# A linear-attention block with a quantised feed-forward on eight cores: eight tiles through K ahead of V, and each tile normalised right behind its own statistics

## The chip, the cores and the metric

The kernel runs on the 8 cores of one Trainium2 chip, one sequence of the batch on each core, with no traffic between the cores. The metric is the device time of the slowest core in microseconds (us).

## What is computed

Per sequence x has 4096 tokens of 1024 numbers. The block is

```python
h = layernorm(x)
q, k, v = split(h @ W_qkv.T)             # 16 heads of 64
q = exp(-0.5 * q**2);  k = exp(-0.5 * k**2)
kv    = einsum('nd,ne->de', k, v)        # per head, over all 4096 tokens
k_sum = k.sum(over tokens)
z = 1 / (q . k_sum + 1e-6)
x = x + (q @ kv * z) @ W_proj.T + b_proj
h = layernorm(x)
x = x + fp6_blocks(h) @ fp6_blocks(W_ffn).T + b_ffn
```

where fp6_blocks rounds blocks of 32 numbers to a 6-bit grid with one scale per block. No query can be finished before kv holds all tokens, so the kernel has two phases.

## The kernel before, in words

Each core works on 32 tiles of 128 tokens. Phase 1 goes over all tiles. A tile of x is loaded into one of four slots of `xr`. VectorE takes its statistics (`stats1`: two BATCH_NORM_STATS2, L465 and L466, and an aggregate, L468), ScalarE makes `rstd` (`rstd1`, L590 and L592, an Ln and an Exp), and VectorE normalises into one of four slots of `ln_tm` (`norm1`, L477, which raises `nrm`). The normalised tile is transposed into `lnT`: tiles 0 to 4 on TensorE (`tr_ln`, L277) with an eviction by ScalarE (`evict_ln`, L596), tiles 5 and up by a DMA transpose that SyncE issues (L232, semaphores `ltr`). Then TensorE makes K and V in groups of eight matmuls of 512 columns (`kv_group`, L291): a group is one half h of one tile n, and groups rotate through four PSUM buffers, `mm0`, `mm1` and the two halves of `att`. ScalarE evicts a K group with a Square and an Exp (`k_half`, L606 and L610) into `kt`, VectorE a V group with a copy (`v_evict`, L484) into `vt`. `kv_acc` (L300) adds the tile's K'V to sums that stay in PSUM; it raises `kvm`.

Every engine's order is written out by hand, and engines meet at semaphores. The start differs from the rest, since the weights have yet to come. `HEAD` = 4 tiles go together: first the first half of K's inner products for each of them, then the second, then K's other half, then both halves of V for the four tiles, and then the sums. From tile HEAD on, TensorE does K, K, the sum of the tile before, V, V for each tile. For the head the orders are:

- GpSimd's queue (POOL): x of tile 1, a quarter of the K weights, x 2, a quarter, x 3, the other half of the K weights, then behind `nrm` 1 x 4 and half of V's weights, behind `nrm` 2 x 5 and the other half of V's (L692 to L705). These loads turn f32 into bf16 on the way, except for x.
- SyncE's queue (SP): x 0, and in a loop over n from 2, behind `nrm` n+1: the transpose of tile n if n > HEAD, the load of tile n+4, and at every third n a load of a piece of the feed-forward weights, at another a transpose of one.
- VectorE: statistics of tile n+1 ahead of normalising tile n, up to tile 5, then the V evictions.
- ScalarE: `rstd` of tiles 0 to 5 with the evictions of transposes 0 to 3 between, and only then the evictions of K.

Phase 2 (queries, their denominator, projection, residual, layernorm, quantisation, feed-forward) is not touched by the change; it uses `wq`, whose four loads POOL issues behind `nrm` 11, 13, 15 and 17.

Of the kernel before, what the change touches and what calls it, by code (L numbers as in the profile page):

```python
# [16 lines left out]
NTOK = 4096  # L17
NT = NTOK // 128
NST = NT // 4
HEAD = 4  # L20


def build_nc():
# [63 lines left out]
    cst = sem("cst")  # L87
    iot = sem("iot")
    xld = [sem("xld%d" % i) for i in range(8)]
    xlp = [sem("xlp%d" % i) for i in range(1, 6)]  # L90
# [51 lines left out]


    def x1_loaded(n):
        return 16 * sum(m not in (1, 2, 3, 4, 5) for m in range(n % 4, n + 1, 4))

    def x_loaded(n):
        first = x1_loaded(NT - 4 + n % 8) if n % 8 < 4 else 0
# [5 lines left out]
    def xdT(n):  # L154
        return ln_tm[:, (n % 3) * D:(n % 3 + 1) * D]

    def kts(n):
        return kt[:, (n % 4) * D:(n % 4 + 1) * D]

    def vts(n):  # L160
        return vt[:, (n % 4) * 1040:(n % 4 + 1) * 1040]
# [26 lines left out]
        return lnT[:, c * NTOK + n * 128:c * NTOK + (n + 1) * 128]  # L188

    def ln_moved(n):  # L190
        return 16 * ((n - HEAD - 1) // 4 + 1)

    def w_cols(w, c, o, width=512):
        return w[:, c * D + o:c * D + o + width]
# [3 lines left out]
        return w[:, 4096 * h + 512 * c:4096 * h + 512 * (c + 1)]  # L198


    groups = [(k, h, n) for k in "kv" for h in range(2) for n in range(HEAD)]
    groups += [(k, h, n) for n in range(HEAD, NT) for k in "kv" for h in range(2)]
    group_no = {g: i for i, g in enumerate(groups)}

# [2 lines left out]


    WF0, WFS = 8, 3
    uses = [("x", n) for n in range(HEAD + 1)]  # L210
    uses.append(("kv", 0))
    use_no = {u: i for i, u in enumerate(uses)}

# [4 lines left out]
    def sync_program(e):  # L218
# [7 lines left out]
                in_=xds(j)).then_inc(wtr[j % 2], 16)  # L226

        load(0, xs1(0), 0)
        for n in range(2, NT):
            e.wait_ge(nrm, n + 1)  # L230
            if n > HEAD:
                e.dma_start_transpose(  # L232
                    out=lnT[:].rearrange("p (c i) -> p c i", c=8)[:, :, 128 * n:128 * (n + 1)],
                    in_=lns(n)).then_inc(ltr[n % 4], 16)
            if n + 4 < NT:
                load(n + 4, xs1(n + 4), n % 4)
            else:
                load(n - 28, xs2(n - 28), n % 4)
            j, r = divmod(n - 5, 3)
            if r == 0 and 0 <= j < 8:  # L240
                if j >= 2:
                    e.wait_ge(wfq, j - 1)
                e.dma_start(out=l2s(j), in_=wf_d[128 * j:128 * (j + 1), :]).then_inc(wf_s[j % 2], 16)
            j, r = divmod(n - 10, 3)
            if r == 0 and 0 <= j < 8:
                wd_transpose(j)
# [25 lines left out]
    def tensor_program(e):  # L272
# [97 lines left out]

        e.wait_ge(cst, 1)
        tr_ln(0)
        for n in range(HEAD):
            if n + 1 < HEAD:
                tr_ln(n + 1)
            if n == 0:
                e.wait_ge(wk_s[0], 16)
            e.wait_ge(tev, n + 1)
            kv_group("k", 0, n, range(4))
        e.wait_ge(wk_s[1], 16)  # L380
        for n in range(HEAD):
            kv_group("k", 0, n, range(4, 8))
        e.wait_ge(wk_s[2], 16)
        for n in range(HEAD):
            kv_group("k", 1, n)
        tr_ln(HEAD)
        e.wait_ge(wv_s[0], 16)
        for n in range(HEAD):
            kv_group("v", 0, n)
        e.wait_ge(wv_s[1], 16)  # L390
        for n in range(HEAD):
            kv_group("v", 1, n)
        for n in range(HEAD - 1):
            kv_acc(n)
        for n in range(HEAD, NT):
            if n == HEAD:
                e.wait_ge(tev, use_no[("x", n)] + 1)
            else:
                e.wait_ge(ltr[n % 4], ln_moved(n))
            kv_group("k", 0, n)  # L400
            kv_group("k", 1, n)
            kv_acc(n - 1)
            kv_group("v", 0, n)
            kv_group("v", 1, n)
# [41 lines left out]
    def vector_program(e):  # L446
# [11 lines left out]

        def stats1(n):
            q = n % 4  # L460
            if 1 <= n <= 5:
                e.wait_ge(xlp[n - 1], 16)
            else:
                e.wait_ge(xld[q], x1_loaded(n))
            e.bn_stats(bns(n, 0), xs1(n)[:, 0:512])  # L465
            e.bn_stats(bns(n, 1), xs1(n)[:, 512:1024])  # L466
            e.drain()  # L467
            e.bn_aggr(mv[:, 2 * q:2 * q + 2], bn(n)).then_inc(st1, 1)  # L468

        def norm1(n):  # L470
            q = n % 4
            e.wait_ge(rst, n + 1)
            if 4 <= n <= HEAD + 4:
                e.wait_ge(ttr, use_no[("x", n - 4)] + 1)
            elif n > HEAD + 4:
# [24 lines left out]
            e.tensor_tensor(blk(dst), blk(y8[:]), s6[:].broadcast_to([128, 32, 32]),  # L500
                            ALU.mult).then_inc(done, 1)

        for n in range(7):
            stats1(n)
            if 1 <= n:
                norm1(n - 1)
        for h in range(2):
            for n in range(HEAD):
                v_evict(h, n)
        for n in range(HEAD, NT):  # L510
            v_evict(0, n)
# [74 lines left out]
    def scalar_program(e):  # L586
# [15 lines left out]
        def k_half(h, n):  # L602
            i = group_no[("k", h, n)]
            k = count("k", i) - 1
            e.wait_ge(kmm, k + 1)
            e.activation(sqs(k), mm[i % 4], AF.Square).then_inc(ksq, 1)  # L606
            e.drain()
            if h == 0 and n >= 4:
                e.wait_ge(kvm, n - 3)
            e.activation(kts(n)[:, 512 * h:512 * (h + 1)], sqs(k), AF.Exp, scale=-0.5).then_inc(kex, 1)  # L610

        def q_exp(i):
# [31 lines left out]
                         scale=rstd[:, q:q + 1]).then_inc(nr2, 1)  # L644

        e.wait_ge(cst, 1)
        for n in range(6):
            rstd1(n)
            if 1 <= n <= HEAD:
                evict_ln(n - 1)  # L650
        for h in range(2):
            for n in range(HEAD):
                k_half(h, n)
        evict_ln(HEAD)
        for n in range(HEAD, NT):
            if n + 2 < NT:
                rstd1(n + 2)
# [27 lines left out]
    def gpsimd_program(e):  # L685
# [24 lines left out]
        for i in range(4):  # L710
# [68 lines left out]
```

## Time and profile before

| | us |
|---|---|
| three runs: median | 658.51 |
| lowest, highest | 657.71, 658.87 |
| the profiled execution | 654.65 |
| its span on the slowest core, core 7 | 653.1 |
| spans of the eight cores | 644.0 to 653.1 |
| TensorE busy in the span | 602.5 (92%) |
| VectorE, ScalarE, GpSimd busy | 388.6, 368.6, 159.8 |
| mean granted TensorE clock on core 7 | 0.986 |

The profile is of one execution on its slowest core; its times count from that core's first instruction. TensorE is PE, VectorE DVE, ScalarE ACT, GpSimd POOL, SyncE SP. A PE row's duration includes its pipeline, so consecutive rows overlap a little. Bytes in rows of DMAs that turn f32 into bf16 are counted at the bf16 end.

### The profile page before, as it was taken

The numbers are of one execution on the slowest core, as the hardware profiler recorded it, in microseconds if no ns is written. First come the engines' busy times: TensorE is split into PE (matmuls) and PEld (weight loads), VectorE is DVE, ScalarE is ACT, GpSimd is POOL, SyncE is SP. The second block draws the span as 40 slices with busy tenths as digits, with TensorE's granted clock in tenths as the row PEclk, the third lists the DMA queues.
The fourth block names the chain that finished last, engine by engine and source line by source line (L and its number), as shares of the span: only waits on it lengthen the run. The fifth ranks groups of instructions, "written<-read, shape, count | busy, mean of one in ns | idle before, by whom it ended". The sixth has DMA issues, their size and how long they took to land.

```text
span 653.1 us, 10955 instructions; the slowest of 8 cores (644.0 to 653.1 us)
## 1 busy us (share of the span) xinstructions
PE 602.5 (92%) x3520; PEld 334.0 (51%) x3520; DVE 388.6 (60%) x585; ACT 368.6 (56%) x687; POOL 159.8 (24%) x87
## 2 busy tenths in 40 slices
PE   1479999989999999988899999999999999999875
PEld 0235444434444444465566565656565656565532
DVE  4223346646557756454757575757575757575784
ACT  2241333323433334368878787878787878787740
POOL 3000000000000000023252525252525252535250
PEclk9889999989999999999999999999999999999998
DMA  8991378985777765223032535252525252524133
GB/s 170 212 207 39 56 142 134 202 178 107 200 178 167 155 149 142 65 66 129 18 124 86 162 82 161 82 161 83 162 80 163 81 162 82 162 81 129 51 96 130
DMA packets 87945, 82.26 MB, mean 126 GB/s; under 512 B 72656, under 2 KB 72656, under 8 KB 87504
## 3 DMA queue, kind: packets, MB, share of 16 engines
q1 hardware_dynamic: 85296, 70.53, 39.1%
q0 software_dynamic: 2592, 11.01, 10.0%
q8 instruction: 30, 0.49, 0.3%
q14 instruction: 27, 0.22, 0.1%
HBM read 55.57 MB, written 16.78 MB: 111 GB/s over the span
## 4 chain that ended last, share of the span: by engine, by line
PE 81%; DMA 8%; DVE 4%; issue 2%; ACT 1%; DVEq 1%; ACTq 1%; SPq 0%; POOL 0%; POOLq 0%
PE ffp L366 16%; PE att L353 16%; PE mm L315 16%; PE mm L291 15%; PE att L291 14%; DMA xr<-x 5%; DMA lnT<-ln_tm 2%; PE kvp L327 2%; PE ffp L300 1%; DMA ln_tm<-xdb 1%; DVE y L498 1%; DVE xdb L500 1%; DVEq L493 1%; DVEq L467 1%; DVE tr L492 1%
## 5 line engine op out<-in xcount | busy, mean ns | idle before, releaser
L353 PE MATMUL att<-wk_sb,wv_sb 128*128 128x512 bf16 x512 | 120.9, 379 | 3.4 <-DVE wv_sb L549 3.4
L721 POOL TENSOR_TENSOR xr<-xr,kt 128x1024 f32<-128x1024 f32 x32 | 75.3, 2355 | 198.5 <-DVE wv_sb L549 190.4
L366 PE MATMUL ffp<-wd_sb,ln_tm 128*128 128x512 bf16 x512 | 117.0, 382 | 7.3 <-DMA ln_tm<-xdb 5.8
L291 PE MATMUL mm<-wk_sb,lnT 128*128 128x512 bf16 x480 | 113.8, 391 | 7.8 <-DMA lnT<-ln_tm 4.2
L315 PE MATMUL mm<-lnT,wq_sb 128*128 128x256 bf16 x1024 | 117.2, 273 | 0.0
L315 PEld LDWEIGHTS mm<-lnT,wq_sb 128*128 128x128 bf16 x1024 | 100.1, 98 | 17.6
L291 PE MATMUL att<-wv_sb,lnT 128*128 128x512 bf16 x480 | 108.4, 379 | 0.0
L562 DVE SCALAR_TENSOR_TENSOR xr<-att,xr 128x1024 f32<-128x1024 f32 x32 | 39.2, 1225 | 105.3 <-PE att L353 105.3
L484 DVE CAST vt<-att 128x512 bf16<-128x512 f32 x60 | 41.4, 690 | 90.1 <-PE att L291 90.1
L717 POOL TENSOR_TENSOR xr<-xr,kt 128x1024 f32<-128x1024 f32 x32 | 75.5, 2364 | 76.4 <-DMA kt<-bffn 76.4
L590 ACT ACTIVATE lv<-mv,eps 128x1 f32<-128x1 f32 x32 | 9.4, 294 | 130.4 <-DVE mv L468 130.4
L366 PEld LDWEIGHTS ffp<-wd_sb,ln_tm 128*128 128x128 bf16 x512 | 50.1, 98 | 63.6 <-issue 10.8
L291 PEld LDWEIGHTS mm<-wk_sb,lnT 128*128 128x128 bf16 x480 | 47.7, 100 | 68.4 <-issue 16.6
L353 PEld LDWEIGHTS att<-wk_sb,wv_sb 128*128 128x128 bf16 x512 | 49.9, 98 | 51.6 <-issue 4.9
L291 PEld LDWEIGHTS att<-wv_sb,lnT 128*128 128x128 bf16 x480 | 45.8, 98 | 50.0
L622 ACT ACTIVATE vt<-kvp,eps 128x512 f32<-128x512 f32 x64 | 44.0, 687 | 32.1 <-PE kvp L327 31.9
L606 ACT ACTIVATE sqb<-mm 128x512 f32<-128x512 f32 x60 | 34.9, 582 | 27.9 <-PE mm L291 27.9
L614 ACT ACTIVATE sqb<-mm 128x512 f32<-128x512 f32 x64 | 38.1, 595 | 16.7 <-PE mm L315 16.7
L626 ACT ACTIVATE vt<-vt 128x512 bf16<-128x512 f32 x64 | 40.3, 630 | 9.1 <-issue 0.8
L610 ACT ACTIVATE kt<-sqb 128x512 bf16<-128x512 f32 x64 | 40.3, 630 | 7.0 <-issue 0.4
L618 ACT ACTIVATE wv_sb<-sqb 128x512 bf16<-128x512 f32 x64 | 40.3, 630 | 6.0
L569 DVE TENSOR_TENSOR xr<-ffp,xr 128x1024 f32<-128x1024 f32 x32 | 39.0, 1219 | 6.4 <-PE ffp L366 6.4
(77 smaller groups left out, 553.8 us busy)
## 6 DMA issues: line engine op xcount, KB each, us to landing
xr<-x SPq DMA_DIRECT2D x59, 512.0 KB, 4.3
out<-xr SPq DMA_DIRECT2D x32, 512.0 KB, 2.9
l<-wf SPq DMA_DIRECT2D x8, 512.0 KB, 7.2
xr<-x POOLq DMA_DIRECT2D x5, 512.0 KB, 14.3
wv_sb<-wv POOLq DMA_DIRECT2D x2, 1024.0 KB, 25.9
wq_sb<-wq POOLq DMA_DIRECT2D x4, 512.0 KB, 8.8
xr<-wp POOLq DMA_DIRECT2D x4, 512.0 KB, 7.1
wk_sb<-wk POOLq DMA_DIRECT2D x2, 512.0 KB, 11.4
```

Source lines behind the costliest of these rows:

```text
L291: m = e.matmul(mm[i % 4], lnT_tile(c, n), w_half(w, c, h), start=(c == 0), stop=(c == 7))
L315: m = e.matmul(mm[i % 2][:, 256 * j:256 * (j + 1)], w_cols(wq, c, 128 * (2 * p + j), 128), lnT[:, c * NTOK + st * 256:c * NTOK + (st + 1) ...
L353: m = e.matmul(mm[2 + g], qs(4 * st + c // 2)[:, o:o + 128], w_half(wk, c, g), start=(c == 0), stop=(c == 7))
L366: m = e.matmul(kvp[g], xdT(n)[:, 128 * c:128 * (c + 1)], w_cols(wd, c, 512 * g), start=(c == 0), stop=(c == 7))
L484: e.tensor_copy(vts(n)[:, 520 * h:520 * (h + 1)].rearrange("p (b k) -> p b k", k=130)[:, :, 0:128], mm[group_no[("v", h, n)] % 4].rearrang ...
L562: e.scalar_tensor_tensor(x, att[:], 1.0, x, ALU.mult, ALU.add, accum_out=rsum[:, q:q + 1]).then_inc(rs1, 1)
L610: e.activation(kts(n)[:, 512 * h:512 * (h + 1)], sqs(k), AF.Exp, scale=-0.5).then_inc(kex, 1)
L618: e.activation(qs(i), sqs(i), AF.Exp, scale=-0.5).then_inc(qex, 1)
L622: e.activation(lnz(i), kvp[2], AF.Ln, bias=eps6[:]).then_inc(zln, 1)
L626: e.activation(zb(i), lnz(i), AF.Exp, scale=-1.0).then_inc(zex, 1)
L717: e.tensor_tensor(xs2(n), xs2(n), bp_bc, ALU.add).then_inc(xb, 1)
L721: e.tensor_tensor(xs2(n), xs2(n), bf_bc, ALU.add).then_inc(xf, 1)
```

## The change

`HEAD` becomes 8. The first four tiles (`FIRST`) keep their order through K. Then tiles 4 to 7 go through K, half by half, ahead of every V group; tile 4 is transposed by TensorE, tiles 5 to 7 by DMA as before (`PET` = 5). V follows for the first four tiles, then for tiles 4 to 7, with the sums between. K of tiles 4 to 7 is kept in the memory of `wq`, which is free until its third and fourth load; the third load also waits for the sums of eight tiles.

x of tiles 4 to 7 is loaded by POOL's queue (before: 4 and 5 there, 6 and 7 by SP's), each behind the `nrm` that frees its slot, and all of them ahead of the V weights. SP's first load behind x 0 is now that of tile 8. The loads of the feed-forward weights start at n = 8, not 5. VectorE normalises a tile right behind its statistics, all through the head; the statistics of tiles 8, 9 and 10 and the normalising of 8 and 9 stand among the V evictions. ScalarE takes `rstd` and the transpose's eviction of a tile together, and `rstd` of tiles 4 and up among the K evictions.

```diff
-HEAD = 4
+HEAD = 8
+FIRST = 4
+PET = 5
...
     def kts(n):
+        if FIRST <= n < HEAD:
+            return wq[:, n * D:(n + 1) * D]
         return kt[:, (n % 4) * D:(n % 4 + 1) * D]
+
+    def kt_free(n):
+        return n - 7 if n < HEAD + 4 else n - 3
...
-    groups = [(k, h, n) for k in "kv" for h in range(2) for n in range(HEAD)]
+    groups = [("k", h, n) for h in range(2) for n in range(FIRST)]
+    groups += [("k", h, n) for n in range(FIRST, HEAD) for h in range(2)]
+    groups += [("v", h, n) for h in range(2) for n in range(FIRST)]
+    groups += [("v", h, n) for n in range(FIRST, HEAD) for h in range(2)]
     groups += [(k, h, n) for n in range(HEAD, NT) for k in "kv" for h in range(2)]
...
-        for n in range(2, NT):
+        for n in range(4, NT):
             e.wait_ge(nrm, n + 1)
-            if n > HEAD:
+            if n >= PET:
                 e.dma_start_transpose(
...
-            j, r = divmod(n - 5, 3)
+            j, r = divmod(n - 8, 3)
...
-        tr_ln(HEAD)
-        e.wait_ge(wv_s[0], 16)
-        for n in range(HEAD):
-            kv_group("v", 0, n)
-        e.wait_ge(wv_s[1], 16)
-        for n in range(HEAD):
-            kv_group("v", 1, n)
-        for n in range(HEAD - 1):
-            kv_acc(n)
-        for n in range(HEAD, NT):
-            if n == HEAD:
-                e.wait_ge(tev, use_no[("x", n)] + 1)
+        tr_ln(FIRST)
+        for n in range(FIRST, HEAD):
+            if n < PET:
+                e.wait_ge(tev, n + 1)
             else:
                 e.wait_ge(ltr[n % 4], ln_moved(n))
+            kv_group("k", 0, n)
+            kv_group("k", 1, n)
+        for h in range(2):
+            e.wait_ge(wv_s[h], 16)
+            for n in range(FIRST):
+                kv_group("v", h, n)
+        for n in range(FIRST - 1):
+            kv_acc(n)
+        for n in range(FIRST, HEAD):
+            kv_group("v", 0, n)
+            kv_acc(n - 1)
+            kv_group("v", 1, n)
+        for n in range(HEAD, NT):
+            e.wait_ge(ltr[n % 4], ln_moved(n))
...
-        for n in range(7):
+        for n in range(HEAD):
             stats1(n)
-            if 1 <= n:
-                norm1(n - 1)
+            norm1(n)
         for h in range(2):
-            for n in range(HEAD):
+            for n in range(FIRST):
                 v_evict(h, n)
+            stats1(HEAD + h)
+            norm1(HEAD + h)
+        for n in range(FIRST, HEAD):
+            v_evict(0, n)
+            v_evict(1, n)
+        stats1(HEAD + 2)
...
-        for n in range(6):
+        for n in range(FIRST):
             rstd1(n)
-            if 1 <= n <= HEAD:
-                evict_ln(n - 1)
-        for h in range(2):
-            for n in range(HEAD):
-                k_half(h, n)
-        evict_ln(HEAD)
+            evict_ln(n)
+        for n in range(FIRST):
+            k_half(0, n)
+        k_half(1, 0)
+        rstd1(4)
+        k_half(1, 1)
+        k_half(1, 2)
+        rstd1(5)
+        k_half(1, 3)
+        evict_ln(4)
+        for n in range(FIRST, HEAD):
+            if n + 2 < HEAD:
+                rstd1(n + 2)
+            k_half(0, n)
+            k_half(1, n)
+        rstd1(HEAD)
+        rstd1(HEAD + 1)
...
         def load_x(n):
+            if n >= 4:
+                e.wait_ge(nrm, n - 3)
...
-        e.wait_ge(nrm, 1)
-        load_x(4)
-        e.dma_start(out=wv[:, 0:4096], in_=wv_d[:, 0, :]).then_inc(wv_s[0], 16)
-        e.wait_ge(nrm, 2)
-        load_x(5)
-        e.dma_start(out=wv[:, 4096:8192], in_=wv_d[:, 1, :]).then_inc(wv_s[1], 16)
+        for n in range(FIRST, HEAD):
+            load_x(n)
+        for h in range(2):
+            e.dma_start(out=wv[:, 4096 * h:4096 * (h + 1)], in_=wv_d[:, h, :]).then_inc(wv_s[h], 16)
         for i in range(4):
             e.wait_ge(nrm, 11 + 2 * i)
+            if i == 2:
+                e.wait_ge(kvm, HEAD)
```

Two places show what moves. First TensorE at the start of phase 1, behind the second K half of the first four tiles (`wk_sb` are K's weights, `wv_sb` V's, `mm` and `att` the PSUM buffers, x16 two groups of eight). Before:

```order
L291 MATMUL mm<-wk_sb,lnT 128x512 x16
L291 MATMUL att<-wk_sb,lnT 128x512 x16
L277 MATMUL tr<-ident,ln_tm 128x128 x8
L291 MATMUL mm<-wv_sb,lnT 128x512 x16
L291 MATMUL att<-wv_sb,lnT 128x512 x16
L291 MATMUL mm<-wv_sb,lnT 128x512 x16
L291 MATMUL att<-wv_sb,lnT 128x512 x16
```

and now:

```order
L303 MATMUL mm<-wk_sb,lnT 128x512 x16
L303 MATMUL att<-wk_sb,lnT 128x512 x16
L289 MATMUL tr<-ident,ln_tm 128x128 x8
L303 MATMUL mm<-wk_sb,lnT 128x512 x16
L303 MATMUL att<-wk_sb,lnT 128x512 x16
L303 MATMUL mm<-wk_sb,lnT 128x512 x16
L303 MATMUL att<-wk_sb,lnT 128x512 x16
L303 MATMUL mm<-wv_sb,lnT 128x512 x16
L303 MATMUL att<-wv_sb,lnT 128x512 x16
L303 MATMUL mm<-wv_sb,lnT 128x512 x16
L303 MATMUL att<-wv_sb,lnT 128x512 x16
```

Eight K groups of tiles 4 to 7 now stand between the transpose of tile 4 and the first V group. Second the start of SP's queue, with what each instruction waits for (`xr` is x, `l` the feed-forward weights). Before:

```order
L220 DMA xr<-x 128x1024
L220 DMA xr<-x 128x1024 [waits nrm] x3
L232 DMA_TRANSPOSE lnT<-ln_tm 128x8x128 [waits nrm]
L220 DMA xr<-x 128x1024
L243 DMA l<-wf 128x1024
```

and now:

```order
L232 DMA xr<-x 128x1024
L232 DMA xr<-x 128x1024 [waits nrm]
L244 DMA_TRANSPOSE lnT<-ln_tm 128x8x128 [waits nrm]
L232 DMA xr<-x 128x1024
L244 DMA_TRANSPOSE lnT<-ln_tm 128x8x128 [waits nrm]
L232 DMA xr<-x 128x1024
L244 DMA_TRANSPOSE lnT<-ln_tm 128x8x128 [waits nrm]
```

Two of the three loads ahead of the first transpose have gone to POOL's queue, the remaining one is that of tile 8, and the first load of feed-forward weights comes three transposes later.

## Rows read from the trace of the kernel before

**Rows 1.** The page: the chain that ended last, shares of the span by engine

```profile
PE 81%; DMA 8%; DVE 4%; issue 2%; ACT 1%; DVEq 1%; ACTq 1%; SPq 0%; POOL 0%; POOLq 0%
```

**Rows 2.** TensorE's waits over the span: us in total, times, longest

```profile
PE mm L291 <- DMA lnT<-ln_tm: 4.2, 3, 2.1
```

**Rows 3.** Timeline of TensorE, 0 to 70: start us, us, idle before

```profile
30.60 3.50 PE L291 MATMUL att<-wk_sb,lnT 128*128 128x512 bf16 x8
...
40.99 5.13 PE L291 MATMUL mm<-wk_sb,lnT 128*128 128x512 bf16 x16 [3.44 <-ACT sqb L606]
...
60.22 3.62 PE L291 MATMUL att<-wv_sb,lnT 128*128 128x512 bf16 x16
63.67 0.51 PE L300 MATMUL ffp<-vt,kt 128*128 128x129 bf16 x6
```

**Rows 4.** Timeline of VectorE, 18 to 40

```profile
18.32 0.69 DVE L465 BATCH_NORM_STATS2 bn<-xr 128x6 f32<-128x512 f32 x1 [2.90 <-DMA xr<-x]
...
27.26 0.69 DVE L465 BATCH_NORM_STATS2 bn<-xr 128x6 f32<-128x512 f32 x1 [6.66 <-DMA xr<-x]
...
28.74 0.79 DVE L477 TENSOR_SCALAR ln_tm<-xr,mv,rstd 128x1024 bf16<-128x1024 f32 x1
38.13 0.69 DVE L465 BATCH_NORM_STATS2 bn<-xr 128x6 f32<-128x512 f32 x1 [8.60 <-DMA xr<-x]
```

**Rows 5.** Timeline of ScalarE, 39 to 42

```profile
39.79 0.29 ACT L590 ACTIVATE lv<-mv,eps 128x1 f32<-128x1 f32 x1 [7.87 <-DVE mv L468]
...
40.27 0.58 ACT L606 ACTIVATE sqb<-mm 128x512 f32<-128x512 f32 x1
...
41.46 0.58 ACT L606 ACTIVATE sqb<-mm 128x512 f32<-128x512 f32 x1
```

**Rows 6.** Timeline of POOL: issue of the last K and the last V weights

```profile
4.40 0.57 POOL L699 DMA_DIRECT2D wk_sb<-wk  x1
...
16.50 0.55 POOL L705 DMA_DIRECT2D wv_sb<-wv  x1
```

**Rows 7.** DMA issues in short windows at 4.4, 16.5, 20.7, 42.8, 44.5: last number us to landing

```profile
wk_sb<-wk POOLq DMA_DIRECT2D x1, 1024.0 KB, 20.9
...
wv_sb<-wv POOLq DMA_DIRECT2D x1, 1024.0 KB, 28.0
...
xr<-x SPq DMA_DIRECT2D x1, 512.0 KB, 14.7
...
lnT<-ln_tm SPq DMA_TRANSPOSE x1, 4.6
...
xr<-x SPq DMA_DIRECT2D x1, 512.0 KB, 6.9
```

**Rows 8.** Timeline of SP's queue, 36 to 60

```profile
42.80 1.65 SPq L232 DMA_TRANSPOSE lnT<-ln_tm  x1
44.51 0.54 SPq L220 DMA_DIRECT2D xr<-x  x1
```

**Rows 9.** DMA queues, 18.3 to 44.5: packets, MB, share of 16 engines (q0 POOL's, q1 SP's)

```profile
q0 software_dynamic: 695, 3.99, 83.2%
q1 hardware_dynamic: 451, 1.46, 17.0%
```

**Rows 10.** DMA queues, 20.6 to 35.3

```profile
q0 software_dynamic: 468, 2.47, 85.8%
q1 hardware_dynamic: 186, 0.70, 13.8%
```

**Rows 11.** DMA in 80 to 87.2 (one transpose, one load) and, last row, 131 to 136

```profile
q1 hardware_dynamic: 1200, 0.79, 60.4%
...
lnT<-ln_tm SPq DMA_TRANSPOSE x1, 3.1
...
lnT<-ln_tm SPq DMA_TRANSPOSE x1, 9.0
```

**Rows 12.** Windows of core 7, 42 to 44: window, busy of PE, PEld, DVE, ACT, POOL, PEclk, DMA

```profile
42.00:44.00 2.00, 2.00 (x6) 0.66 (x5) 0.73 (x1) 1.84 (x5) 0.00 (x0) 0.50 0.82 172
```

More of the change, by code:

```diff
@@ L89, in build_nc @@
     xld = [sem("xld%d" % i) for i in range(8)]
-    xlp = [sem("xlp%d" % i) for i in range(1, 6)]
+    xlp = [sem("xlp%d" % i) for i in range(1, HEAD)]
     wk_s = [sem("wk0_s"), sem("wk1_s"), sem("wk2_s")]
@@ L144, in x1_loaded @@
     def x1_loaded(n):
-        return 16 * sum(m not in (1, 2, 3, 4, 5) for m in range(n % 4, n + 1, 4))
+        return 16 * sum(not 1 <= m < HEAD for m in range(n % 4, n + 1, 4))
     def x_loaded(n):
@@ L190, in ln_moved @@
     def ln_moved(n):
-        return 16 * ((n - HEAD - 1) // 4 + 1)
+        return 16 * ((n - PET) // 4 + 1)
     def w_cols(w, c, o, width=512):
@@ L209, in build_nc @@
     WF0, WFS = 8, 3
-    uses = [("x", n) for n in range(HEAD + 1)]
+    uses = [("x", n) for n in range(PET)]
     uses.append(("kv", 0))
@@ L372, in tensor_program @@
         tr_ln(0)
-        for n in range(HEAD):
-            if n + 1 < HEAD:
+        for n in range(FIRST):
+            if n + 1 < FIRST:
                 tr_ln(n + 1)
@@ L380, in tensor_program @@
         e.wait_ge(wk_s[1], 16)
-        for n in range(HEAD):
+        for n in range(FIRST):
             kv_group("k", 0, n, range(4, 8))
         e.wait_ge(wk_s[2], 16)
-        for n in range(HEAD):
+        for n in range(FIRST):
             kv_group("k", 1, n)
-        tr_ln(HEAD)
-        e.wait_ge(wv_s[0], 16)
-        for n in range(HEAD):
-            kv_group("v", 0, n)
-        e.wait_ge(wv_s[1], 16)
-        for n in range(HEAD):
-            kv_group("v", 1, n)
-        for n in range(HEAD - 1):
-            kv_acc(n)
-        for n in range(HEAD, NT):
-            if n == HEAD:
-                e.wait_ge(tev, use_no[("x", n)] + 1)
+        tr_ln(FIRST)
+        for n in range(FIRST, HEAD):
+            if n < PET:
+                e.wait_ge(tev, n + 1)
             else:
                 e.wait_ge(ltr[n % 4], ln_moved(n))
+            kv_group("k", 0, n)
[12 more added lines that the diff above has]
+            e.wait_ge(ltr[n % 4], ln_moved(n))
             kv_group("k", 0, n)
@@ L460, in stats1 @@
             q = n % 4
-            if 1 <= n <= 5:
+            if 1 <= n < HEAD:
                 e.wait_ge(xlp[n - 1], 16)
@@ L472, in norm1 @@
             e.wait_ge(rst, n + 1)
-            if 4 <= n <= HEAD + 4:
+            if 4 <= n < PET + 4:
                 e.wait_ge(ttr, use_no[("x", n - 4)] + 1)
-            elif n > HEAD + 4:
+            elif n >= PET + 4:
                 e.wait_ge(ltr[n % 4], ln_moved(n - 4))
@@ L501, in quant @@
                             ALU.mult).then_inc(done, 1)
-        for n in range(7):
+        for n in range(HEAD):
             stats1(n)
-            if 1 <= n:
-                norm1(n - 1)
+            norm1(n)
         for h in range(2):
-            for n in range(HEAD):
+            for n in range(FIRST):
                 v_evict(h, n)
+            stats1(HEAD + h)
[4 more added lines that the diff above has]
+        stats1(HEAD + 2)
         for n in range(HEAD, NT):
@@ L607, in k_half @@
             e.drain()
-            if h == 0 and n >= 4:
-                e.wait_ge(kvm, n - 3)
+            if h == 0 and n >= HEAD:
+                e.wait_ge(kvm, kt_free(n))
             e.activation(kts(n)[:, 512 * h:512 * (h + 1)], sqs(k), AF.Exp, scale=-0.5).then_inc(kex, 1)
@@ L646, in scalar_program @@
         e.wait_ge(cst, 1)
-        for n in range(6):
+        for n in range(FIRST):
             rstd1(n)
-            if 1 <= n <= HEAD:
-                evict_ln(n - 1)
-        for h in range(2):
-            for n in range(HEAD):
-                k_half(h, n)
-        evict_ln(HEAD)
+            evict_ln(n)
+        for n in range(FIRST):
+            k_half(0, n)
[13 more added lines that the diff above has]
+        rstd1(HEAD + 1)
         for n in range(HEAD, NT):
```

## The prediction

> **What bounds the kernel now.** I read the page's chain first: 81% of the span is TensorE [rows 1]. So the time falls only where TensorE idles or runs at its half clock, and the change touches nothing behind the first 100 us but the order of a few loads. The list of TensorE's waits has 4.2 us for late transposes of later tiles [rows 2], which this change does not aim at. The timeline of TensorE shows the rest: at 30.60 eight matmuls take 3.50 us, at 40.99 it starts again after 3.44 us idle and sixteen take 5.13 us, and from then on it does not stop: sixteen in 3.62 us, starts 3.45 us apart (60.22 to 63.67) [rows 3]. The last V group of the first four tiles ends at 60.22 + 3.62 = 63.84. By then 16 groups (8 of K, 8 of V) are done. The change's whole worth is when the first 16 groups are done afterwards, since the work behind them is the same.
>
> Why so late? VectorE has tile 3 at 18.32 but normalises it only at 28.74, behind the statistics of tile 4 at 27.26; and it has tile 5 only at 38.13, having idled 8.60 us for its load [rows 4]. ScalarE takes its first K eviction at 40.27, because the `rstd` of tile 5, from 39.79 on, stands ahead of it; one eviction then follows the other by 1.19 us [rows 5]. The third view is the DMAs. The last K weights leave at 4.40, the last V weights at 16.50 [rows 6] and land 20.9 and 28.0 us later, at 25.3 and 44.5; a load of x on SP's queue, with POOL's queue full, needed 14.7 us [rows 7]. The transpose of tile 5 left at 42.80 and landed 4.6 us later, at 47.4; the load behind it left at 44.51 and needed 6.9 us [rows 7, 8]. From 18.3 to 44.5 the two queues together fill the 16 engines: 83.2 + 17.0% [rows 9]. That is what the sum hangs on.
>
> **What is gained early.** Tile 3 arrives at 18.32 in either kernel. Statistics 1.5 us (27.26 to 28.74), `rstd` 0.5 (39.79 to 40.27) with a little for the hand-overs, normalising 0.8 give 21.5 instead of 29.5 [rows 4, 5]. TensorE then works without a gap: at half clock for about 4 us as at 30.60 [rows 3], the first K half of four tiles done by about 29.2, the second (weights at 25.3) four groups of 1.73 us later, 36.1. ScalarE's evictions run from 26.6 at 1.19 us [rows 5] with two `rstd` among them; tile 4 is normalised at 34.1, tile 5 at 37.1, tile 4's transpose is evicted at 38.3. K of tile 4 ends at 38.3 + 3.5 = 41.9: ten groups, where the kernel before had four.
>
> **What it then waits for.** Tiles 5, 6 and 7 are transposed by DMA on SP's queue, issued at about 37.2, 40.2 and 44.7 (each behind its `rstd`, which stands behind K evictions of ScalarE). Each has a load of x ahead of it: tile 8's leaves at 34.1. POOL's queue is then full of V weights. The kernel before has no transpose that starts well inside that load, so I bound it. From below: 4.6 us [rows 7]. From above: nothing on SP's queue gets through until the V weights are in. I take the upper end, by this account. A load of x costs 1.4 us of all 16 engines: 13.8% of 14.7 us for 186 packets, 128 of them a load [rows 10]. A transpose costs 3.0 us: 60.4% of 7.2 us is 4.35 for one and one load, less 1.4 [rows 11]. From 18.3 POOL's queue holds what it held before, 83.2% of 26.2 = 21.8 us [rows 9], and now tiles 6 and 7, 2.8 more: 24.6. It runs alone until 34.1, so 8.8 us are left. With 86% of the engines, the share it had beside SP's loads [rows 10], these end at 34.1 + 10.2 = 44.3, and SP's queue has in that time moved 1.4 us: just tile 8's load. Then the transpose of tile 5: 44.3 + 3.0 = 47.3. The kernel before had the same bytes through by 47.4, so I take **47.4**; the reordering moves no byte ahead of the limit.
>
> TensorE idles 41.9 to 47.4 and restarts at the half clock, 1.2 of 2.4 GHz: the granted clock was 0.50 from 42 to 44 after the smaller gap of 3.44 [rows 12], and sixteen took 5.13 in place of 3.62, 1.5 more [rows 3]. So tile 5 runs from 47.4 for 3.45 + 1.5 to 52.4, tile 6 to 55.8 (its transpose is in 4.35 us after the first, at 51.8), tile 7 waits for its own at 47.4 + 8.7 = 56.1 and ends at 59.7. Against 63.84 that is **4.1 us**. Had no transpose been late, K would end at 52.9 (worked out under A below), 10.9 us earlier; more than half of that is lost to the queue.
>
> **The other edits.** Two loads moved from SP's queue to POOL's: counted above. Wait of POOL for `nrm` 2, 3, 4 ahead of tiles 5, 6, 7: they come at 14, 18 and 21.5, when the queue still holds the last K weights until 25.3, so nothing; without that cover the V weights would slip by as much as the wait. V weights at 44.3 are needed at 59.7: free. K of tiles 4 to 7 in `wq`'s memory: no instruction more; the third load of `wq` waits for the sums of eight tiles, long done at its `nrm`. Statistics and normalising of tiles 8 and 9 between V evictions: 3 us each on VectorE; they delay an eviction of a group whose PSUM buffer is wanted three groups (5 us) later: nothing, and if VectorE had more queued there, TensorE would wait for the V eviction. FFN weight loads start three tiles later at the same places of the loop, and the last falls at tile 29: between 0 and one more late transpose, 2.1 us at most by the longest one of [rows 2]. I take 0, for the wait stays of the same kind. The rule of order on all other tiles is unchanged, so the 4.2 us stay.
>
> **Sum.** The profiled execution took 654.65 us, 653.1 of them span. It lies 3.9 below the median of three runs, 658.51. Less 4.1 it gives 650.5; for the median I say **654.4 us**.
>
> **Rivals.** (A) *The transposes get through beside the V weights.* For it: beside loads of Wq one landed in 9.0 us [rows 11], and 4.6 is the lower end. With 9.0 they land at 46.2, 49.2 and 53.7: K ends at 58.2, gain 5.6. With 4.6 each is in before it is wanted, the last at 49.3: K ends at 52.9, gain 10.9. Time 647.6 to 652.9, say 651. Against it: by the code a row of V weights is 16 KB of source and one of Wq 4, and x needed 14.7 us beside rows of 16. The Trainium skill ("DMA: Bandwidth & Descriptors", section "Queues, rings and completion order") has an engine change queues after each packet, and a packet can hold a run of descriptors. By that rule the 67 small pieces that a transpose has on each engine (1072 over 16) would need few turns, which is this rival, and the sum would be nearer 651 than 654.4; the trace supports it only in part, since 468 packets of POOL's queue went beside 186 of SP's. Chance 0.20.
>
> (B) *The gain is eaten up:* small pieces beside V weights slow the whole, the weights end near 47.5, tile 5 lands at 50.5, K ends at 62.8: 1 us gained, 657.4. For it: the engines are full and 1072 pieces are added to them. Against: the total was the same before. That K of tiles 5 to 7 does not lie beside the arrival of the V weights at all, so that the change does only a quarter of what it says, is part of my forecast; here the quarter is lost too. Chance 0.15.
>
> (C) *Slower: loads and transposes of SP's queue go one after the other.* The load behind the transpose landed at 51.4, 4.0 us after it [rows 7, 8]; a transpose alone takes 3.1 [rows 11]. If a pair costs 7.1 and not 4.35, tile 7 lands at 47.4 + 14.2 = 61.6, K ends at 65.2, 1.4 later than 63.84: 659.9. It decides from a landing of tile 7 after 60.2. Against: the engines were 60.4% busy over a pair, not full. Chance 0.09.
>
> (D) My forecast, 2 to 5.5 us gained, 653.0 to 656.5: 0.56.
>
> **How the numbers follow.** About 0.2%, 1.3 us, is what a measurement of this kernel can tell from no change. Faster: D and A, 0.76. Same: B, 0.15. Slower: C, 0.09. The range runs from the middle of A, 649.5 (a gain of 9), to just short of C, 659.3; outside lie the best end of A (0.06), most of C, and little else.
>
> **What will show it.** Right: tile 3 normalised by 22; first K eviction by 27; TensorE waits at `ltr` of tile 5 for some 5 us ending near 47.4, and at half clock after; V weights land near 44 to 46; the last K of tile 7 ends near 59.7 (the sixteenth group ended at 63.84 [rows 3]); from there both do the same work at the same pace. Wrong: if the wait for tile 5 is under 2 us (A), if V weights land after 47 (B), if the largest wait is at tile 7 (C), or if the waits for transposes of later tiles grow above 4.2 us.

## The result and the profile after

Over the runs of the first comparison the change took 648.78 us (median of four) against 658.51; the ratio is 0.988, 95% interval 0.983 to 0.993, that is 4.7 to 11.2 us less. In some executions, whatever the kernel, the cores of one die show a lower granted clock (0.81 to 0.83 in one of r11) and take longer; such slow ones, here 683.93 us of the kernel before, are left out of every ratio. Timed again beside the kernel before on one chip (r1 below) the ratio was 0.990, 0.987 to 0.993, about 6.6 us. The forecast was 654.4, 4.1 us less: the sign is right, the size was put too small, and the median lies 0.7 us under the low end of the range, 649.5; the ratio times 658.51 is 650.5, inside it. The profiled execution took 649.53 us, its span 648.0 on core 6, 5.1 less than the 654.65 and 653.1 of before.

TensorE's timeline of the change at its start (start us, us, idle before and what ended it):

```profile
23.36 3.40 PE L303 MATMUL att<-wk_sb,lnT 128*128 128x512 bf16 x8
...
30.23 3.62 PE L303 MATMUL mm<-wk_sb,lnT 128*128 128x512 bf16 x16
33.68 3.62 PE L303 MATMUL att<-wk_sb,lnT 128*128 128x512 bf16 x16
...
39.93 5.30 PE L303 MATMUL mm<-wk_sb,lnT 128*128 128x512 bf16 x16 [2.19 <-ACT lnT L619]
47.33 5.30 PE L303 MATMUL att<-wk_sb,lnT 128*128 128x512 bf16 x16 [2.10 <-DMA lnT<-ln_tm]
52.47 3.62 PE L303 MATMUL mm<-wk_sb,lnT 128*128 128x512 bf16 x16
55.92 3.62 PE L303 MATMUL att<-wk_sb,lnT 128*128 128x512 bf16 x16
59.38 3.62 PE L303 MATMUL mm<-wv_sb,lnT 128*128 128x512 bf16 x16
```

This answers to [rows 3]. The sixteenth group ends at 55.92 + 3.62 = 59.54 (forecast 59.7, before 63.84), and tile 5 starts at 47.33 (forecast 47.4). One thing in between is new: tile 4 waited 2.19 us for its eviction and then ran at the half clock, 5.30 us, so the wait for tile 5 shows as 2.1 us and not as the 5 forecast; the landing is the same. It is nearly the same on all eight cores: the transpose of tile 5 was issued between 37.0 and 39.0 us and landed between 46.6 and 47.6, so the later it was issued, the less time it took (7.8 to 10.6 us).

VectorE and ScalarE, answering to [rows 4] and [rows 5]: tile 3's statistics and its normalising, then ScalarE's first K eviction.

```profile
19.52 0.69 DVE L483 BATCH_NORM_STATS2 bn<-xr 128x6 f32<-128x512 f32 x1 [2.23 <-DMA xr<-x]
...
21.85 0.81 DVE L495 TENSOR_SCALAR ln_tm<-xr,mv,rstd 128x1024 bf16<-128x1024 f32 x1 [0.77 <-ACT rstd L615]
```

```profile
27.90 0.60 ACT L629 ACTIVATE sqb<-mm 128x512 f32<-128x512 f32 x1 [3.25 <-PE mm L303]
```

The eviction now waits for TensorE, where before TensorE waited for it. Both that normalising and this eviction came 0.7 to 0.9 us later than the forecast's signs (tile 3 was to be normalised by 22 and was at 22.66, the eviction was to come by 27): x of tile 3 arrived at 19.52 on this core and not at 18.32. On the mean core it arrived at 18.7, before at 18.3. SP's queue, answering to [rows 8], and the landings, to [rows 7], in windows at 23.7 and 24.2 (first half of V's weights, then both together), 35.5 (load of tile 8) and 39.0 (transpose of tile 5):

```profile
35.52 0.33 SPq L232 DMA_DIRECT2D xr<-x  x1
39.03 3.28 SPq L244 DMA_TRANSPOSE lnT<-ln_tm  x1
42.37 1.36 SPq L232 DMA_DIRECT2D xr<-x  x1
43.83 2.19 SPq L244 DMA_TRANSPOSE lnT<-ln_tm  x1
46.07 0.57 SPq L232 DMA_DIRECT2D xr<-x  x1
48.15 1.24 SPq L244 DMA_TRANSPOSE lnT<-ln_tm  x1
```

```profile
wv_sb<-wv POOLq DMA_DIRECT2D x1, 1024.0 KB, 14.4
...
wv_sb<-wv POOLq DMA_DIRECT2D x2, 1024.0 KB, 17.8
...
xr<-x SPq DMA_DIRECT2D x1, 512.0 KB, 10.4
...
lnT<-ln_tm SPq DMA_TRANSPOSE x1, 8.1
```

The mean of both V halves is 17.8, so the second, issued at 24.3, took 21.2 and was in at 45.5; the load of tile 8 at 45.9; the transpose at 39.03 + 8.1 = 47.1. Those of tiles 6 and 7 landed 5.6 and 4.9 us after their issue, at 49.4 and 53.0, before TensorE wanted them; the forecast had 51.8 and 56.1. The issue of tile 5's transpose alone held SP for 3.28 us, against 1.65 in [rows 8].

TensorE's waits over the span, answering to [rows 2] (the second row is the wait for tile 5 above):

```profile
PE mm L303 <- DMA lnT<-ln_tm: 2.8, 2, 2.5
...
PE att L303 <- DMA lnT<-ln_tm: 2.1, 1, 2.1
```

One core is a poor witness for such waits. Over the eight cores, those behind 64 us are 1.76 us on the mean core before (0.5 to 4.2) and 0.9 in the change. The first query group of phase 2 starts at 273.5 us on the mean core before and at 268.1 in the change; that number, called the start of phase 2 below, holds all that phase 1 gains. Phase 2 is the same work at the same pace.

### The profile page after: what moved, and what is told of

Read it like the earlier page. It is cut to its first block, busy times and chain, and to the rows that moved or that the text cites. A ratio compares the mean times of both kernels' runs of the same rounds, so it can differ in the third digit from the quotient of the medians.

```text
span 648.0 us, 10952 instructions; the slowest of 8 cores (639.5 to 648.0 us)
## 1 busy us (share of the span) xinstructions
PE 605.3 (93%) x3520; PEld 334.7 (52%) x3520; DVE 389.5 (60%) x585; ACT 368.6 (57%) x687; POOL 161.1 (25%) x89
## 4 chain that ended last, share of the span: by engine, by line
PE 84%; DMA 6%; DVE 3%; ACT 2%; issue 2%; ACTq 1%; DVEq 1%; POOL 0%; SPq 0%; POOLq 0%
PE att L365 16%; PE att L303 16%; PE ffp L378 16%; PE mm L327 16%; PE mm L303 15%; DMA lnT<-ln_tm 3%; DMA xr<-x 2%; PE kvp L339 2%; PE ffp L312 2%; DVE y L516 1%; DVE tr L510 1%; ACTq L630 1%; DVEq L511 1%; PE kvp L312 1%; DVE xr L592 1%
## 5 line engine op out<-in xcount | busy, mean ns | idle before, releaser
L378 PE MATMUL ffp<-wd_sb,ln_tm 128*128 128x512 bf16 x512 | 118.7, 386 | 6.7 <-DMA ln_tm<-xdb 5.2
L303 PE MATMUL mm<-wk_sb,lnT 128*128 128x512 bf16 x448 | 106.7, 393 | 5.0 <-DMA lnT<-ln_tm 2.8
L303 PE MATMUL att<-wv_sb,lnT 128*128 128x512 bf16 x448 | 101.5, 379 | 0.0
L502 DVE CAST vt<-att 128x512 bf16<-128x512 f32 x56 | 38.6, 690 | 74.1 <-PE att L303 74.1
L303 PEld LDWEIGHTS mm<-wk_sb,lnT 128*128 128x128 bf16 x448 | 44.9, 101 | 61.3 <-issue 12.2
L303 PEld LDWEIGHTS att<-wv_sb,lnT 128*128 128x128 bf16 x448 | 42.8, 98 | 46.7
L637 ACT ACTIVATE sqb<-mm 128x512 f32<-128x512 f32 x64 | 38.1, 595 | 16.8 <-PE mm L327 16.7
L649 ACT ACTIVATE vt<-vt 128x512 bf16<-128x512 f32 x64 | 40.3, 630 | 8.9 <-issue 0.4
L641 ACT ACTIVATE wv_sb<-sqb 128x512 bf16<-128x512 f32 x64 | 40.3, 630 | 6.0
L629 ACT ACTIVATE sqb<-mm 128x512 f32<-128x512 f32 x56 | 32.6, 583 | 19.3 <-PE mm L303 19.3
L666 ACT ACTIVATE l<-xr,nb,rstd 128x1024 f32<-128x1024 f32 x32 | 39.7, 1240 | 2.2
## 6 DMA issues: line engine op xcount, KB each, us to landing
xr<-x POOLq DMA_DIRECT2D x7, 512.0 KB, 12.5
wv_sb<-wv POOLq DMA_DIRECT2D x2, 1024.0 KB, 17.8
```

The lines of the kernel that those rows point to most:

```text
L303: m = e.matmul(mm[i % 4], lnT_tile(c, n), w_half(w, c, h), start=(c == 0), stop=(c == 7))
L378: m = e.matmul(kvp[g], xdT(n)[:, 128 * c:128 * (c + 1)], w_cols(wd, c, 512 * g), start=(c == 0), stop=(c == 7))
L641: e.activation(qs(i), sqs(i), AF.Exp, scale=-0.5).then_inc(qex, 1)
L649: e.activation(zb(i), lnz(i), AF.Exp, scale=-1.0).then_inc(zex, 1)
L666: e.activation(l2s(n), xs2(n), AF.Identity, bias=nb[:, q:q + 1], scale=rstd[:, q:q + 1]).then_inc(nr2, 1)
```

## The experiments

Each comparison ran on one chip with the kernel before beside it (medians 653.7 to 654.8 us there); us less are the ratio times that median. The start of phase 2 is the mean over the eight cores of the one profiled execution; it scatters by about 1 us between executions (in r11 the first sums already come 1.3 us earlier than before, at 61.9 and not 63.2, though its edit touches nothing that TensorE needs until then).

| run | ratio to before (95%) | us less | start of phase 2 |
|---|---|---|---|
| r1_change_again | 0.990 (0.987 to 0.993) | 6.6 | 266.7 |
| r2_norm_alone | 0.986 (0.983 to 0.990) | 9.0 | 262.9 |
| r3_order_alone | 0.997 (0.995 to 1.000) | 1.7 | 270.3 |
| r4_te_transposes | 0.993 (0.990 to 0.996) | 4.6 | 264.8 |
| r5_dve_alone | 1.001 (0.997 to 1.005) | -0.7 | 273.9 |
| r6_act_alone | 0.994 (0.990 to 0.997) | 4.2 | 268.6 |
| r7_wv_held | 0.985 (0.980 to 0.990) | 9.8 | 263.8 |
| r8_wv_rows | 0.993 (0.989 to 0.998) | 4.3 | 267.9 |
| r9_k4_between | 0.985 (0.983 to 0.986) | 10.1 | 261.3 |
| r10_tr_first | 0.989 (0.987 to 0.992) | 6.9 | 264.6 |
| r11_wf_late | 0.997 (0.995 to 0.999) | 1.9 | 270.5 |
| r12_combined | 0.982 (0.978 to 0.985) | 12.1 | 260.5 |

**The change again.**

> The change as it is, timed five times against the kernel before on one chip. My theory, that all of the gain lies in the start (4.3 us on the profiled cores, 63.84 to 59.54 for the first sixteen groups) with about 1 us from fewer late transposes behind it, gives 652.5 to 654.5 us beside 658.5. The rival, that the change also shortens something behind the start, gives 648 to 650, as the median of the first four runs.

6.6 us, between the two; the interval, 4.5 to 8.7, leaves out neither of them. More than the start gives is likely, and r11 shows a part of it.

**The orders of VectorE and ScalarE alone**, with four tiles ahead and the old loads:

```diff
-        for n in range(7):
+        for n in range(6):
             stats1(n)
-            if 1 <= n:
-                norm1(n - 1)
+            norm1(n)
+        stats1(6)
...
-        for n in range(6):
+        for n in range(HEAD):
             rstd1(n)
-            if 1 <= n <= HEAD:
-                evict_ln(n - 1)
-        for h in range(2):
-            for n in range(HEAD):
-                k_half(h, n)
+            evict_ln(n)
+        for n in range(HEAD):
+            k_half(0, n)
+        k_half(1, 0)
+        rstd1(4)
+        for n in range(1, HEAD):
+            k_half(1, n)
         evict_ln(HEAD)
+        rstd1(5)
```

> Four tiles through K as before and the loads as before; only the order on VectorE and ScalarE is changed: each tile is normalised behind its own statistics, and the rstd of tiles 4 and 5 no longer stands ahead of the K evictions. If the order of the tiles is what gains, this alone gains 2 us or less. My theory is that TensorE was held by those two orders and by the arrival of the weights alone: first half of V's weights in at 35.2, second at 44.5, so V's second half runs from 44.5 and the first sixteen groups end near 51.5, 12 us before the 63.84 of before and 8 before the 59.5 of the change: 646 to 648 us.

It took 9.0 us off, more than the whole change by its median (the intervals overlap), and the trace shows why. TensorE of r2_norm_alone, core 0:

```profile
32.64 3.62 PE L291 MATMUL att<-wk_sb,lnT 128*128 128x512 bf16 x16
...
36.76 3.40 PE L291 MATMUL mm<-wv_sb,lnT 128*128 128x512 bf16 x15
39.99 3.62 PE L291 MATMUL att<-wv_sb,lnT 128*128 128x512 bf16 x16
44.92 3.61 PE L291 MATMUL mm<-wv_sb,lnT 128*128 128x512 bf16 x16 [1.31 <-DMA wv_sb<-wv]
48.37 3.62 PE L291 MATMUL att<-wv_sb,lnT 128*128 128x512 bf16 x15
```

V follows K without a gap, waits 1.31 us for its second half, and the sixteenth group ends at 52.0, as forecast within half a microsecond, 7.5 us before that of the change. The start is as the theory has it. The whole is not: 646 to 648 beside 658.5 meant 10.5 to 12.5 us less, and 9.0 (interval 6.8 to 11.2) came. On cores 1, 3, 4 and 5 TensorE also waits 0.8 to 2.2 us for a V eviction of VectorE, and the waits for late transposes are 2.2 us on the mean core, not fewer than before.

**The eight tiles with the old order of normalising**, each tile behind the next one's statistics. This is an edit of the change: ScalarE's new order and all loads stay.

```diff
         for n in range(HEAD):
             stats1(n)
-            norm1(n)
+            if 1 <= n:
+                norm1(n - 1)
+        norm1(HEAD - 1)
```

> The change with each tile normalised behind the statistics of the next one, as before; the eight tiles through K, the loads and ScalarE's order stay. My theory: tile 3 is then normalised near 29.5 and not 21.9, the K groups move back by 7 us, into the time that TensorE waited for the transpose of tile 5; that one is late by the queue and not by its norm, so the time rises by 0 to 2 us over the change. The rival, that normalising early is most of the gain, gives 4 to 7 us more than the change.

1.7 us under before, 4.9 over the change: the rival held and my account did not. TensorE, core 3:

```profile
29.02 1.01 PE L289 MATMUL tr<-ident,ln_tm 128*128 128x128 bf16 x8 [4.95 <-DVE ln_tm L495]
...
45.62 3.61 PE L303 MATMUL mm<-wk_sb,lnT 128*128 128x512 bf16 x16 [2.12 <-ACT lnT L621]
51.40 5.30 PE L303 MATMUL att<-wk_sb,lnT 128*128 128x512 bf16 x16 [2.17 <-DMA lnT<-ln_tm]
```

The 7 us of delay did not all go into the wait for tile 5, as that wait is only 2 to 5 us long, and the transposes moved back too. Late normalising holds more than its own tile: POOL's loads of tiles 4 to 7 wait for `nrm`, and the V weights behind them left at 29 to 30 us and not at 22 to 24, so POOL's queue was full for longer, and the transpose of tile 5 landed at 48.7 to 52.0 over the eight cores. Of the two parts, then, the order of normalising is the one that gains. That the eight tiles, with the loads that come with them, take some of it away is what the medians say, 9.0 without them and 6.6 with them; these intervals overlap, but phase 2 also starts 3.8 us earlier in r2 than in r1.

**Which engine's order?** The two halves of r2's diff, each alone.

> The kernel before with VectorE's order alone changed: each tile normalised behind its own statistics. ScalarE still makes rstd of tiles 4 and 5 ahead of its first K eviction. Theory: ScalarE's order is what held TensorE, so its first K eviction stays near 40.3 and the time is the same as before within 1 us. The rival, that VectorE's order alone carries the gain of r2_norm_alone, gives 8 to 10 us less than before.

> The kernel before with ScalarE's order alone changed: rstd of tiles 4 and 5 behind the K evictions. Tile 3 is still normalised behind the statistics of tile 4, near 29.5. Theory: K's first half ends near 37, then nothing waits: K ends near 44, V near 58, the first sums start near 57.5 in place of 63.2: 5 to 6 us less than before, so that both orders are needed for the 10 of r2_norm_alone. The rival, that each gives half by itself, gives 5 us here too, but then r5_dve_alone gives 5 as well.

VectorE's order alone gained nothing (-0.7, interval around 0), ScalarE's alone 4.2, both 9.0. Both forecasts of the theory hold to 1.5 us (5 to 6 was said for ScalarE's). TensorE of r6, core 1, still gets tile 3 late, but then goes on without a wait:

```profile
29.55 1.01 PE L277 MATMUL tr<-ident,ln_tm 128*128 128x128 bf16 x8 [7.24 <-DVE ln_tm L477]
...
36.83 3.62 PE L291 MATMUL mm<-wk_sb,lnT 128*128 128x512 bf16 x16
```

VectorE, then TensorE, of r5, core 6, where tile 3 is normalised at 21.09 and its transpose is done at 23:

```profile
21.09 0.81 DVE L477 TENSOR_SCALAR ln_tm<-xr,mv,rstd 128x1024 bf16<-128x1024 f32 x1 [0.77 <-ACT rstd L592]
```

```profile
32.38 1.87 PE L291 MATMUL att<-wk_sb,lnT 128*128 128x512 bf16 x4 [7.51 <-ACT lnT L596]
...
41.76 3.79 PE L291 MATMUL mm<-wk_sb,lnT 128*128 128x512 bf16 x9 [3.56 <-ACT sqb L606]
```

Both waits are now for ScalarE: it stands at the rstd of tile 4 ahead of the eviction of tile 3's transpose, and at that of tile 5 ahead of K's evictions.

**Where the eight tiles lose it: three trials on the transposes of tiles 5 to 7**, each an edit of the change. On TensorE instead of by DMA (`PET` = 8, a `tr_ln(n + 1)` between the K halves of tile n, and its eviction between those of ScalarE):

> The change with tiles 5 to 7 transposed by TensorE and evicted by ScalarE instead of by DMA. My theory, that K of these tiles waits for DMA transposes that come through only when the V weights are in: the waits for lnT at the start vanish, K of tile 7 ends near 54.5 instead of 59.5, 4 to 5 us under the change. The rival, that the loads of x themselves or the rstd chain hold these tiles: no more than 1 us under it.

The second half of V's weights held back:

```diff
         for h in range(2):
+            if h == 1:
+                e.wait_ge(ltr[3], ln_moved(7))
             e.dma_start(out=wv[:, 4096 * h:4096 * (h + 1)], in_=wv_d[:, h, :]).then_inc(wv_s[h], 16)
```

> The change with the second half of V's weights issued only when the transpose of tile 7 has landed. Theory, that the transposes of tiles 5 to 7 get through only when POOL's queue is empty: the first of them lands near 42 to 43 in place of 47, issue to landing 3 to 5 us in place of 8 to 10, the wait for it vanishes, K of tile 7 ends near 55 in place of 58, and the V weights (landing near 59) are still in time: 2 to 3 us under the change. Rival, that the landing is set by the tile's own chain or by SP's queue: no shift of the landing.

SP's load of tile 8 behind the transpose of tile 5:

```diff
+            if n == 5:
+                load(8, xs1(8), 0)
-            if n + 4 < NT:
+            if n == 4:
+                pass
+            elif n + 4 < NT:
```

> The change with the load of tile 8 issued behind the transpose of tile 5 and not ahead of it. If that load ahead on SP's queue is what delays the transpose, it lands 3 to 4 us earlier (43 to 44). If it is POOL's queue of V weights, as r7_wv_held says, it lands at the same 46 to 47.5, and the time is that of the change within 1.5 us.

r7 shows the queue at work. The landing of tile 5's transpose on its core 2, issued at 36.49:

```profile
lnT<-ln_tm SPq DMA_TRANSPOSE x1, 3.8
```

and TensorE there:

```profile
37.59 3.40 PE L303 MATMUL mm<-wk_sb,lnT 128*128 128x512 bf16 x15 [2.40 <-ACT lnT L619]
40.83 3.62 PE L303 MATMUL att<-wk_sb,lnT 128*128 128x512 bf16 x16
46.58 5.30 PE L303 MATMUL mm<-wk_sb,lnT 128*128 128x512 bf16 x16 [2.13 <-DMA lnT<-ln_tm]
```

With the second half of V's weights held back the same transpose lands in 3.8 us, at 40.3, and not in 8.1 (3.1 to 3.8 over the eight cores, landing at 40.2 to 41.8); tile 5 starts at 40.83 without a wait. The run is 9.8 us under before, some 3 under the change (each by its own ratio), as forecast; the interval, 6.4 to 13.2, overlaps that of the change, and the start of phase 2, 263.8 against 266.7 in r1, says the same 3 us. One wait is left, the 2.13 us in the last row: the transpose of tile 6, issued at 39.63 behind a load of x on SP's own queue, took 6.7 us (4.9 to 6.8 over the cores) with POOL's queue empty. So V's weights are not all that makes a transpose late.

r10 corrects the picture further. With the load of tile 8 out of its way the transpose of tile 5, issued at 38.30 on core 2, landed at 44.4 while V's weights were still coming:

```profile
lnT<-ln_tm SPq DMA_TRANSPOSE x1, 6.1
```

Over the eight cores it took 5.4 to 7.5 us and landed at 43.4 to 44.9. So "nothing on SP's queue gets through until the V weights are in" was too strong: the queue is slow, and the load ahead was 2 to 3 us of the lateness. The delay then moves on: the transpose of tile 6 took 8.7 us on core 2, and TensorE waited 3.87 us for it. The start of phase 2 moved by 2.1 us on the mean core, the time by no more than is uncertain. In r4 the waits for lnT at the start are gone, yet the first V group starts at 56.4 on the mean core against 57.9 in r1: 1.5 us, and not 4 to 5. Three more transposes and waits of 0.4 us for two of their evictions took 2.5 us, and the slow sixteen of tile 4, hidden in the change by the wait behind them, now stood on the path; in total r4 is not told apart from the change.

**Smaller rows on POOL's queue**, each half of V's weights as four DMAs of 1024 columns:

> The change with each half of V's weights loaded as four DMAs with source rows of 4 KB in place of one with rows of 16; the same bytes in the same queue order. If the two queues take turns by the piece, smaller pieces on POOL's queue let SP's through faster: the load of tile 8 lands in 5 to 7 us and not 10.4, the transpose of tile 5 in 4 to 6 and not 8 to 10, V's weights a little later: 1 to 2 us under the change. If the engines are shared by bytes or time, nothing moves by more than 1 us.

The time did not move for the better. Windows at 34.9 and 38.4 on core 1, the load of tile 8 and the transpose:

```profile
xr<-x SPq DMA_DIRECT2D x1, 512.0 KB, 11.2
...
lnT<-ln_tm SPq DMA_TRANSPOSE x1, 8.8
```

against 10.4 and 8.1. Over the eight cores the load took 8.5 to 11.2 us (10.2 to 13.3 in the change), not the 5 to 7 forecast, and the transpose 8.6 to 9.9 (7.8 to 10.6), landing at 46.3 to 47.8 as in the change. The profile counts 1656 packets on POOL's queue from 24 to 46 us on the mean core, for 3.9 MB, against 817 for 4.0 in the change: they did become smaller.

The Trainium skill ("DMA: Bandwidth & Descriptors", section "Queues, rings and completion order") has the engines change between queues at each packet. With twice as many packets on POOL's queue SP's had 18.9% of the engines in that window, against 17.3% in the change and 21.8% in r1, so this trial shows no faster turn, and the length of a row is not what makes the transposes late. Whether the packets that the profile counts are those at which an engine turns, no run here shows.

**The feed-forward loads alone**, in the kernel before:

```diff
-            j, r = divmod(n - 5, 3)
+            j, r = divmod(n - 8, 3)
```

> The kernel before with the eight loads of feed-forward weights each three tiles later, the part of the change that I put at nothing. Theory: same within 1 us. Rival: these loads make transposes of later tiles late (4.2 us of waits on the profiled core, with restarts at half clock behind them), and their move is the part of the gain that the start does not show: 1 to 3 us under the kernel before.

1.9 us less, interval 0.8 to 3.1: the rival. TensorE's waits on its slowest core:

```profile
PE mm L291 <- DMA lnT<-ln_tm: 1.5, 2, 1.1
```

On the mean core they fell from 1.76 to 0.45 us. A late transpose costs more than its wait, as TensorE may restart at half clock behind it. Why three tiles later is better the runs don't show; POOL loads Wq from `nrm` 11 on in either kernel, and fewer of its loads may meet those of SP.

**A better order.** r2 and K of tile 4 between V's halves (its result in the memory of `wq`), then the later feed-forward loads as well. Of r9 the diff shows TensorE's new place for tile 4; the evictions, tile 4's sum and the third load of `wq` are moved to fit:

```diff
+        e.wait_ge(tev, use_no[("x", HEAD)] + 1)
+        for h in range(2):
+            kv_group("k", h, HEAD)
         e.wait_ge(wv_s[1], 16)
```

> r2_norm_alone (four tiles ahead, V's weights issued early, both orders changed) and K of tile 4 between the two halves of V, its result kept in the memory of wq. Theory: in r2_norm_alone TensorE idles 1 to 2 us for the second half of V's weights (in at 44.5) and partly restarts at half clock; with 3.5 us of K work there the wait goes, and 18 groups are done near 53.5 in place of 16 near 52: 1.5 to 3 us under r2_norm_alone, 12 under the kernel before. Rival: the evictions of the V groups, queued behind the normalising of tile 5 on VectorE, hold the K groups of tile 4 in their place: no gain over r2_norm_alone.

> r9_k4_between with the feed-forward weights loaded three tiles later, as in r11_wf_late. If the two are independent, 9.5 to 10 us of the first and 1.5 to 2 of the second add up to 11 to 12 us under the kernel before, and the waits for late transposes behind the start, 2.4 us on the mean core in r9_k4_between, fall to about 0.5. If the loads collide with others at their new place, the time is that of r9_k4_between.

r9 is 10.1 us under before, 1.1 under r2 by the medians, which their intervals don't tell apart; the start of phase 2 gained 1.6. The forecast was 1.5 to 3 under r2 and 12 under before, so both gains came out below it. r12 is 12.1 under before, interval 9.7 to 14.5, the largest gain of all and clear of r1's 4.5 to 8.7. TensorE of r12, core 2, shows no gap between K and V:

```profile
40.02 3.62 PE L295 MATMUL att<-wv_sb,lnT 128*128 128x512 bf16 x16
43.47 3.62 PE L295 MATMUL mm<-wk_sb,lnT 128*128 128x512 bf16 x16
46.92 3.62 PE L295 MATMUL att<-wv_sb,lnT 128*128 128x512 bf16 x15
50.38 3.62 PE L295 MATMUL mm<-wv_sb,lnT 128*128 128x512 bf16 x16
```

The sum of parts, 10.1 + 1.9, comes out by the medians, but r9's own interval, 9.0 to 11.3, overlaps r12's, so the rival, the time of r9, is not ruled out; the late waits fell from 2.4 only to 1.6 us on the mean core, with one core at 6.7, where 0.5 was forecast.

## Why the prediction was right and where it was not

- **What held TensorE at the start.** Right, and now shown by taking parts away: ScalarE's order first (r6), VectorE's only with it (r5, r2), then the arrival of weights.
- **The transpose of tile 5 at 47.4, K to 59.7.** The numbers came out (47.3 and 59.5 on the profiled core). That the landing hangs on the queue and not on the issue is shown by the eight cores of the change, 46.6 to 47.6 whatever the issue, and by r7. Two pieces inside were off: nothing was to get through beside the V weights, while r10 shows 5.4 to 7.5 us for a transpose without a load ahead; and the 5.5 us of idle time were in part tile 4's matmuls at half clock after a wait of 2.2 us that I had in the account (tile 4's transpose behind 36.1, its eviction done at 38.3) and charged nothing for: K of tile 4 ended at 39.93 + 5.30 = 45.2 and not at 41.9. They cancelled, since only the landing counted. The end at 59.7 was luck in part as well: it was to come from a wait for tile 7 until 56.1, but that transpose was in at 53.0, and on the profiled core tiles 6 and 7 followed tile 5 without a wait. Nor was r3 as the account had it: it would have hidden late normalising, and 4.9 us came back, as late normalising also holds up POOL's loads.
- **The step that failed** is in "The other edits": feed-forward loads "between 0 and one more late transpose, ... I take 0". I had bounded them as a loss only. Alone they gained 1.9 us (r11). The start gave 4.3 us on the profiled cores and about 4.5 on the mean one (first sums 9.3 us later with eight more groups, 13.8 us, ahead of them, in the first profile; 5.3 by the same sum in r1); 1 to 2 us more come from here. No run takes the later feed-forward loads out of the change, but the late waits point the same way: 1.8 to 2.4 us on the mean core in the five kernels with the old places (before, r2, r5, r6, r9), 0.3 to 1.1 in those with the new, save 1.6 in r12. Together these are near the 6.6 us of r1 and inside both intervals; the 9.7 between the medians of the first comparison is more than any trace shows, and its excess stays open.
- **Rivals.** A (transposes get through) is ruled out only just by its own sign, a wait for tile 5 under 2 us: the wait was 2.10 on the profiled core and 1.8 on core 5, shortened by tile 4's matmuls at half clock. By duration the three transposes, 8.1, 5.6 and 4.9 us, lie between A's bounds of 4.6 and 9.0. What speaks against A is that the landing did not follow the issue. Its time, 651, was near the ratio's 650.5 for another reason. B and C did not occur: V's weights were in at 45.5, and tile 7 at 48.15 + 4.9 = 53.0, before its turn at 55.9.
- **What I did not ask** is whether the order of tiles was needed at all. The same views, with V's first half in at 35.2 (issued at 11.51, 23.7 us to landing), would have said that r2 is enough.

## What to carry to other kernels

When a change has two parts, cost each alone: here the reordered normalising with ScalarE's evictions gained 9 us, and the eight tiles, added to it, gave some back by the medians, as they put transposes by DMA behind a full queue. On an in-order engine look for the wait that stands ahead of work already ready, and move it on every engine of the chain, as one alone may gain nothing. Bound the moves of loads that seem free from below as well: a shift of three tiles was worth 1.9 us.

## What the runs showed of the hardware

- Beside f32-to-bf16 loads on POOL's queue and behind a load of x on its own, a transpose on SP's took 7.8 to 10.6 us to land over the eight cores of the change; 5.4 to 7.5 with no load of x ahead (r10); 3.1 to 3.8 with POOL's queue running empty (r7), but 4.9 to 6.8 for the next one there, behind another load of x. Its issue held SP for 3.28 us on the profiled core, in place of 1.45 (r7) and 1.65 (before).
- After 2.19 us idle on one core the next sixteen matmuls took 5.30 us, after 2.12 on another (r3) 3.61. The window of the change from 42 to 44 shows the granted clock at 0.50, its lower level of 1.2 GHz; before it TensorE had idled 2.2 us:

```profile
42.00:44.00 2.00, 2.00 (x6) 0.68 (x5) 1.49 (x4) 0.99 (x2) 0.00 (x0) 0.50 1.31 196
```
